# Five token blocks instead of four, a residual stream kept in place, and elementwise work moved between the engines of a two-layer kernel

## The chip, the cores and the metric

One core of one Trainium2 chip runs the whole program. The metric is the device time of one launch in microseconds (us). It is compared before and after a change; the notation is TensorE = PE, VectorE = DVE, ScalarE = ACT, GpSimd = POOL, SyncE = SP.

## What is computed

The input is 1024 tokens of width 512, in f32. The reference, cut to its core:

```python
xn = layernorm(x)
up, delta = xn @ up_w.T, xn @ gate_w.T - local_point          # S = 128
out = up @ lao.T
for m in 1..6: out += (delta**m / m! * up * (m <= 4 or abs(delta) <= 2.5)) @ fuse[m].T
x = x + out + (silu(xn @ g.T) * (xn @ u.T)) @ down.T          # F = 1248
x = x + xn @ W_base.T + b_base + sparse_lora_experts(xn)      # 8 experts, rank 16
xn = layernorm(x)
xs, gate = split(xn @ W_in.T)                                 # 1024 + 1024 channels
u = silu(conv4(xs) + conv_b)                                  # causal, 4 taps, along the tokens
ts, B, C = rms(split(u @ W_x.T))                              # 32, 16, 16
dt = softplus(ts @ W_dt.T + b_dt)
state[t] = state[t-1] * exp(dt * A) + dt * u * B[t]           # 1024 channels x 16 states
y = (sum_n(state * C) + u * D) * silu(gate)
x = x + y @ W_out.T + xn @ w1.T + b1 + lora(xn)
```

So "layer 0" is the Taylor expansion, the gated FFN and the experts; "layer 1" is the state-space scan and a linear branch. All but the convolution and the scan treats every token alone.

## The kernel before

Channels lie on the 128 partitions and tokens on the free axis, so each dense product is a chain of 128x128 weight tiles against a moving operand of as many columns as a block has tokens. The tokens go through in blocks, `SIZES = (256, 256, 256, 256)` (L15), and the weights are streamed from HBM anew for every block: 512 KB chunks through a ring of four slots, `ring` (L338), and two-slot buffers `down_sb` and `gate_sb`. SP issues these loads in the order in which PE will use them (L490 to L513); a chunk is issued when the one four places ahead of it was used.

The order of work is written out by hand for each engine: `TENSOR_ORDER` (L68), `VECTOR_ORDER` (L119), `SCALAR_ORDER` (L169) and `GPSIMD_ORDER` (L222). A word such as `gu:3++/0` is step `gu`, index 3, for the block two after the row's own, in PSUM bank 0 of the four `fr` banks. Each engine works through its list strictly in that order and waits on semaphores. The dense work of the next block is threaded between the scan steps of the current one. Every step that opens a bank first waits until the last use of this bank is read out (`free`, L524).

The steps that matter here:

- Layer 0. `xsum0`, `mean0`, `sqsum0`, `var0` are the layer norm: sums over the four 128-channel slices (`add_up`, L756 on DVE and L1131 on POOL), a matmul with 1/512, subtraction (L791), squares on ACT, and a product with 1/std (L798 on DVE, L1161 on POOL). `router`, `lora`, `experts`, `loraout` are the experts. `updelta` (L985) and `power` (L826 on DVE for the first block, L1162 on POOL for the others) make the six Taylor terms, `tay` multiplies them. `gu:0..9` and `down:0..9` are the FFN, `base` the linear part. `x1` (L850) adds the accumulator (banks `acc`) to `x_in` and writes `x_sb`.
- Layer 1 ahead of the scan. `mean1`, `var1`, then `winx:0..3` (projection), `conv:0..3` (L858 on DVE for the first block, with operands in SBUF; L1174 on POOL for the others, with `tap` on ACT making the products), `csilu`, `wx`, `rms`, `ct`, `dx:0..3` (a 128x128 tile for each 128 channels, giving the argument of the softplus), `dt_a` and `dt_c` (L1068, L1082, L1194: the softplus, as max(x,0) + log(1+exp(-|x|)) with a correction), `g:0..3` (gate). `ffn1` and `keepx` (L880): the linear branch of layer 1, which is read out into a third residual buffer `xres`.
- The scan. For each of 2 channel groups times 16 states (a unit): `exp` on ACT (L1114) writes dA into PSUM, `bu` on POOL (L1225) the input, `sc` on DVE (L907) scans 128x512 pieces, `tp` on PE (L711) turns each 128x512 piece with four transposes, `st` on DVE (L922) multiplies by C and adds into `yacc`. A block of 256 tokens has 32 units, 64 pieces.
- Afterwards `yt`, `fin`, `wout` (output projection, in the same accumulator banks) and `out` (L929), and the store.

The scan on DVE reads dA from PSUM and bu from SBUF. `wx` is computed for 128 rows: rows 64 and up hold a second copy of the first 64.

Of the kernel before, what the change touches and what calls it, by code (L numbers as in the profile page):

```python
# [36 lines left out]
RX = 16  # L37
LORA_SCALE = 2.0
# [38 lines left out]
    experts+ gu:7+/0 loraout+ gu:8+/1 down:2+ down:3+ gu:9+/2 g:1/3 down:4+ dx:2/3 down:5+ dx:3/0 tp:0/3 tp:1/1
    down:6+ tp:2/1 tp:3/3 down:7+ g:2/1 tp:4/2 tp:5/3 tay:0+ g:3/0 tp:6/1 tp:7/2 tp:8/3 tp:9/0 tp:10/1 down:8+
    tp:11/0 tp:12/1 tp:13/2 down:9+ tay:1+ tp:14/0 tp:15/1 tay:2+ tp:16/0 tp:17/1 tp:18/2 tp:19/3 tay:3+ tp:20/0
    mean1+/1 tp:21/2 tp:22/3 tp:23/0 mean0++/2 var1+ tp:24/0 tp:25/1 var0++ tp:26/0 winx:0+/2 winx:1+/0  # L80
    router++/1 tp:27/2 tp:28/3 updelta++/1 lora++/0 ffn1+ experts++ winx:2+/1 winx:3+/0 tp:29/1 tp:30/2 tp:31/3
# [1246 lines left out]
```

## Time and profile before

| | us |
|---|---|
| median of 3 runs | 844.77 (843.91 to 845.65) |
| the profiled execution's own time | 844.89 |
| its span, first to last instruction | 843.1 |
| PE busy | 735.8 (87%) |
| POOL busy | 608.3 (72%) |
| DVE busy | 591.2 (70%) |
| ACT busy | 507.1 (60%) |
| HBM read | 86.91 MB, 106 GB/s over the span |

The shares are means over very different stages: until the first block reaches its scan, DVE and POOL have little to do, and behind the last block's dense products PE has little to do. A reader therefore cuts the span at the starts of the scans and reads each stretch by itself. PE's busy time is a union of modelled, overlapping matmuls; its rate is read better from the starts of consecutive groups of matmuls.

### The profile page before, as it was taken

How to read it: one execution, taken by the hardware profiler on the slowest of the kernel's cores; microseconds unless marked ns; L12 is line 12 of the kernel's file. 1: busy time of each engine (PE TensorE's matmuls, PEld its weight loads, DVE VectorE, ACT ScalarE, POOL GpSimd, SP SyncE). 2: the span in 40 equal slices, each digit the busy share in tenths (PEclk: the TensorE clock that was granted, in tenths of full speed). 3: DMA queues.
4: the chain of work that ended last, by engine and by line, in shares of the span. 5: the costliest groups of instructions: out<-in, count | busy, mean ns of one | idle time of the engine just before them, and what ended most of it. 6: DMA issues, size and time to landing. Idle time of an engine off the chain costs nothing. (4 is left out here: it accounts for less than half of the span.)

```text
span 843.1 us, 12430 instructions
## 1 busy us (share of the span) xinstructions
PE 735.8 (87%) x3684; PEld 632.2 (75%) x3684; DVE 591.2 (70%) x790; ACT 507.1 (60%) x1230; POOL 608.3 (72%) x494
## 2 busy tenths in 40 slices
...
GB/s 206 118 120 152 197 82 71 193 158 111 211 83 32 88 150 40 260 79 169 144 129 73 113 137 148 130 100 163 117 59 72 172 83 26 50 0 1 2 0 25
DMA packets 34866, 89.87 MB, mean 107 GB/s; under 512 B 3489, under 2 KB 8929, under 8 KB 34801
## 3 DMA queue, kind: packets, MB, share of 16 engines
q1 hardware_dynamic: 28640, 76.93, 27.1%
...
HBM read 86.91 MB, written 2.16 MB: 106 GB/s over the span
## 5 line engine op out<-in xcount | busy, mean ns | idle before, releaser
L907 DVE TENSOR_TENSOR_SCAN hs<-dA,bu 128x512 f32<-128x512 f32 x256 | 301.3, 1210 | 52.0 <-POOL bu L1225 20.5
L1225 POOL TENSOR_TENSOR bu<-du,Bb 128x1024 f32<-128x1024 f32 x128 | 302.2, 2363 | 23.1 <-DVE hs L907 22.4
L1114 ACT ACTIVATE dA<-dt,negA 128x255 f32<-128x255 f32 x512 | 220.1, 464 | 121.9 <-DVE hs L907 119.1
L558 PE MATMUL fr<-xn,ring 128*128 128x256 f32 x992 | 226.2, 386 | 2.3 <-issue 2.3
L561 PE MATMUL fr<-cst,hs 128*128 128x128 f32 x1024 | 159.3, 306 | 65.1 <-DVE hs L907 30.8
L558 PEld LDWEIGHTS fr<-xn,ring 128*128 128x128 f32 x992 | 190.2, 194 | 29.0 <-issue 3.0
L561 PEld LDWEIGHTS fr<-cst,hs 128*128 128x128 f32 x1024 | 134.4, 158 | 90.3 <-issue 39.6
L922 DVE SCALAR_TENSOR_TENSOR yacc<-fr,ct,yacc 128x512 f32<-128x512 f32 x240 | 167.9, 739 | 15.1 <-PE fr L561 14.3
L1142 POOL TENSOR_TENSOR h<-h,sig 128x256 f32<-128x256 f32 x40 | 29.3, 735 | 87.8 <-ACT sig L955 47.1
L558 PE MATMUL acc<-h,down_sb 128*128 128x256 f32 x320 | 74.5, 379 | 0.0
L558 PE MATMUL acc<-z,ring 128*128 128x256 f32 x256 | 61.4, 396 | 5.2 <-DVE x_sb L856 3.3
L558 PEld LDWEIGHTS acc<-h,down_sb 128*128 128x128 f32 x320 | 59.3, 190 | 7.3
L848 DVE TENSOR_TENSOR h<-gcl,fr 128x256 f32<-128x256 f32 x40 | 16.8, 421 | 67.7 <-PE acc L558 66.7
L558 PE MATMUL fr<-xn,gate_sb 128*128 128x256 f32 x256 | 60.9, 393 | 0.0
L558 PEld LDWEIGHTS acc<-z,ring 128*128 128x128 f32 x256 | 49.8, 199 | 13.8 <-DVE x_sb L856 4.0
L558 PEld LDWEIGHTS fr<-xn,gate_sb 128*128 128x128 f32 x256 | 50.2, 199 | 7.3 <-DVE yacc L922 0.2
L1181 POOL TENSOR_TENSOR cv<-cv,pr 128x512 f32<-128x512 f32 x36 | 45.8, 1273 | 3.4
L558 PE MATMUL acc<-q,ring 128*128 128x256 f32 x192 | 44.1, 379 | 0.0
L951 ACT ACTIVATE sig<-gcl 128x256 f32<-128x256 f32 x40 | 16.3, 408 | 44.3 <-DVE gcl L845 43.6
L558 PEld LDWEIGHTS acc<-q,ring 128*128 128x128 f32 x192 | 35.9, 190 | 4.6
L1197 POOL TENSOR_TENSOR ee<-ww,ee 128x512 f32<-128x512 f32 x16 | 20.4, 1274 | 22.5 <-ACT ww L1089 22.5
L1188 POOL TENSOR_TENSOR u<-cv,cs 128x512 f32<-128x512 f32 x16 | 20.8, 1303 | 18.8 <-ACT cs L955 18.8
(125 smaller groups left out, 897.0 us busy)
## 6 DMA issues: line engine op xcount, KB each, us to landing
ring<-chunks SPq DMA_DIRECT2D x88, 512.0 KB, 3.3
...
Bb<-bcast ACTq DMA_DIRECT2D x16, 512.0 KB, 5.6
ring<-res SPq DMA_DIRECT2D x12, 512.0 KB, 4.3
...
out_t<-xres ACTq DMA_DIRECT2D x4, 512.0 KB, 3.9
x_in<-x_t ACTq DMA_DIRECT2D x3, 512.0 KB, 4.2
```

The source lines that it names most:

```text
L558: return nc.tensor.matmul(out, w, x, start=start, stop=stop, skip_group_check=True)
L561: return nc.tensor.matmul(out, x, ident, start=True, stop=True, is_transpose=True, skip_group_check=True)
L848: V.tensor_tensor(h[:, i % 3, 0:tb], gcl[:, at % 3, 0:tb], psum(s, i, c)[:, TB:TB + tb], ALU.mult).then_inc(s_gup, 1)
L907: V.tensor_tensor_scan(hs[:, K % NHS, cols], dA[p % 2][:, :], bu[:, K % NBU, cols], 0.0, ALU.mult, ALU.add).then_inc(s_scan, 1)
L922: V.scalar_tensor_tensor(y, psum("tp", i, c)[:, :], ct[:, c % 2, tc, n:n + 1], y, ALU.mult, ALU.add).then_inc(s_stt, 1)
L951: A(out, src, ACT.Exp, scale=-1.0).then_inc(sem_, 1)
L1114: m = A(dA[p % 2][:, d * tb + 1:(d + 1) * tb], dt[:, j, 1:tb], ACT.Exp, scale=negA[:, j, n:n + 1])
L1142: TT(hh, hh, sig[:, i % 3, 0:tb], ALU.mult).then_inc(s_h, 1)
L1181: TT(cv2, cv2, pr[:, tap, :, 0:tb], ALU.add).then_inc(s_pa, 1)
L1188: TT(u[:, 2 * i:2 * i + 2, 0:tb], cv[:, 2 * (i % 2):2 * (i % 2) + 2, 0:tb], cs[:, :, 0:tb], ALU.mult).then_inc(s_u, 1)
L1197: TT(ee[:, :, 0:tb], ww[:, :, 0:tb], ee[:, :, 0:tb], ALU.subtract).then_inc(s_ec, 1)
L1225: TT(b, du[:, jg * JG:(jg + 1) * JG, 0:tb], Bb[:, n:n + 1, 0:tb].to_broadcast([P, JG, tb]), ALU.mult).then_inc(s_bu, 1)
```

## The change

- Blocks of 128, 256, 256, 256 and 128 tokens: five passes over the weights instead of four.
- One buffer `xx` of four slots takes the place of `x_in`, `x_sb` and `xres`: `x1` writes over its input, `keepx` is gone, `ffn1` opens the accumulation that `wout` continues, and `out` adds bias and residual in one operation. The next blocks' inputs are loaded far ahead. `xn1` gets two slots.
- On DVE the two additions of `add_up` become one reduction into a buffer of its own, `sm0` or `sm1`. Blocks 0 and 1 make their layer-norm sums on DVE, blocks 2 to 4 on POOL. The product with 1/std is always on DVE and reads 1/std from PSUM.
- `power` is always on DVE, seven operations that read delta and |delta| from PSUM (the step `keep` goes); `updelta` on ACT makes two operations instead of three.
- The softplus: b_dt enters the `dx` product as row 64 of `wdt` against a row of ones in `ssm`; ACT takes one |x| over both halves from PSUM and no max; DVE does max(x,0) + log in one operation from PSUM; POOL has three operations left of four.
- `conv` of blocks 0, 1 and 2 is on DVE (before: block 0), of blocks 3 and 4 on POOL with `tap` on ACT.
- The four orders are written anew, with layer 0 running up to two blocks ahead of the scan. Banks of `mean`, `updelta`, `wx` and `dx` are held until DVE has read them.

The diff, cut to its core:

```diff
-SIZES = (256, 256, 256, 256)
+SIZES = (128, 256, 256, 256, 128)
+POOL_CONV = (False, False, False, True, True)
...
 TENSOR_ORDER = (
     """
-    ab:0+/0 mean0+/0 var0+ ab:1+/1 ab:2+/0 router+/1 updelta+/0 lora+/1 experts+ gu:0+/0 gu:1+/1 gu:2+/0 gu:3+/1
...
+    ab:0+/0 mean0+/1 var0+ router+/0 updelta+/1 gu:0+/0 lora+/2 experts+ gu:1+/3 gu:2+/0 gu:3+/1 gu:4+/0 gu:5+/2
...
+    lora++/0 experts++ gu:0++/2 gu:1++/3 down:9+ tay:3+ loraout+ gu:2++/2 mean1+/3 base++ gu:3++/0 var1+
+    gu:4++/1 winx:0+/2 winx:1+/3 winx:2+/2 winx:3+/3 down:0++ down:1++ gu:5++/0 g:0+/1 gu:6++/2 gu:7++/1 wx+/3
+    down:2++ rms+ down:3++ ct+/0 g:1+/3 dx:0+/0 gu:8++/2 gu:9++/0 dx:1+/3 down:4++ down:5++ dx:2+/1 dx:3+/3
+    loraout++ down:6++ down:7++ g:2+/0 down:8++ down:9++
...
-        x_in = sb("x_in", [P, KH, TB])
-        x_sb = sb("x_sb", [P, KH, TB])
+        xx = sb("xx", [P, 4, KH, TB])
...
                 if s in ("mean0", "mean1"):
-                    eng.wait_ge(s_rstd[int(s[-1])], 2 * c + 1)
+                    eng.wait_ge(s_xn[int(s[-1])], c + 1)
                 elif s == "updelta":
-                    eng.wait_ge(s_uds, 3 * c + 3)
+                    eng.wait_ge(s_pow, 7 * c + 7)
                 elif s == "dx":
-                    eng.wait_ge(s_xb, NP * c + i + 1)
+                    eng.wait_ge(s_m, NP * c + i + 1)
...
-            def add_up(src, sq, tb, sem_, n):
-                V.tensor_tensor(sq[:, 0:2, 0:tb], src[:, 0:2, 0:tb], src[:, 2:4, 0:tb], ALU.add).then_inc(sem_, 1)
-                dve.wait_ge(sem_, n + 1)
-                V.tensor_tensor(sq[:, 0, 0:tb], sq[:, 0, 0:tb], sq[:, 1, 0:tb], ALU.add).then_inc(sem_, 1)
+            def add_up(src, sm, tb, sem_):
+                V.tensor_reduce(sm[:, 0:tb], src[:, :, 0:tb].rearrange("p k t -> p t k"), AX_X,
+                                ALU.add).then_inc(sem_, 2)
...
                 elif s == "power":
-                    V.tensor_scalar(keep[:, 0:tb], keep[:, 0:tb], THD, None, ALU.is_le).then_inc(s_pow, 1)
+                    size, delta = psum("updelta", 0, c)[:, 0:tb], psum("updelta", 0, c)[:, TB:TB + tb]
                     for g in range(G):
-                        V.tensor_tensor(q[:, g, 0:tb], q[:, g - 1, 0:tb] if g else up[:, 0:tb], delta[:, 0:tb],
-                                        ALU.mult).then_inc(s_pow, 1)
+                        V.scalar_tensor_tensor(q[:, g, 0:tb], delta, nlp[:, :], q[:, g - 1, 0:tb] if g else up[:, 0:tb],
+                                               ALU.add, ALU.mult).then_inc(s_pow, 1)
...
-                elif s == "keepx":
-                    for mt in range(KH):
-                        V.scalar_tensor_tensor(xres[:, c % 2, mt, 0:tb], out_tile(mt, tb), vec(V_B1 + mt),
-                                               x_sb[:, mt, 0:tb], ALU.add, ALU.add).then_inc(s_keepx, 1)
+                elif s == "dt_c":
+                    dve.wait_ge(s_ln, 2 * at + 1)
+                    V.scalar_tensor_tensor(dt[:, 2 * i:2 * i + 2, 0:tb], halves(psum("dx", i, c), TB)[:, :, 0:tb], 0.0,
+                                           gs[:, :, 0:tb], ALU.max, ALU.add).then_inc(s_m, 1)
...
-                    for d in range(2):
-                        x, b = psum("dx", i, c)[:, d * TB:d * TB + tb], vec(V_BDT + 2 * i + d)
-                        A(ee[:, d, 0:tb], x, ACT.Abs, bias=b).then_inc(s_e, 1)
-                        m = A(xb[:, d, 0:tb], x, ACT.Relu, bias=b)
+                    A(ee[:, :, 0:tb], halves(psum("dx", i, c), TB)[:, :, 0:tb], ACT.Abs).then_inc(s_e, 1)
...
-                elif s in ("var0", "var1"):
-                    l = int(s[-1])
-                    xn, rstd = (xn0, xn1)[l][:, :, 0:tb], (rstd0, rstd1)[l][:, 0:tb]
-                    pool.wait_ge(s_rstd[l], 2 * c + 2)
-                    TT(xn, xn, rstd.unsqueeze(1).to_broadcast([P, KH, tb]), ALU.mult).then_inc(s_xn[l], 1)
-                elif s == "power":
...
-                    TT(xb[:, :, 0:tb], xb[:, :, 0:tb], gs[:, :, 0:tb], ALU.add).then_inc(s_m, 1)
```

## Rows read from the trace of the kernel before

**Rows 1.** Stretches cut at scan starts: us, busy PE PEld DVE ACT POOL, clock, DMA, GB/s.

```profile
0.00:187.30 187.30, 169.34 (x735) 142.41 (x736) 54.61 (x125) 58.01 (x127) 34.78 (x36) 0.96 0.42 144
187.30:618.00 430.70, 416.18 (x2237) 367.21 (x2236) 346.50 (x444) 319.40 (x797) 397.39 (x317) 0.99 0.37 125
618.00:702.40 84.40, 65.92 (x330) 53.19 (x329) 68.11 (x81) 63.60 (x158) 76.23 (x62) 0.88 0.24 82
702.40:764.60 62.20, 37.10 (x175) 31.00 (x174) 59.15 (x70) 39.49 (x90) 57.16 (x48) 0.75 0.08 26
764.60:822.80 58.20, 34.58 (x167) 28.04 (x165) 57.30 (x66) 26.56 (x61) 40.20 (x32) 0.71 0.00 1
822.80:843.10 20.30, 12.73 (x48) 10.37 (x48) 5.52 (x10) 0.00 (x0) 2.49 (x2) 0.75 0.08 26
```

**Rows 2.** PE's timeline: start us, length, line, operation, shape, count.

```profile
159.38 1.85 PE L558 MATMUL fr<-resw,xn 128*128 128x8 f32 x16
161.09 3.27 PE L558 MATMUL fr<-xn,ring 128*128 128x256 f32 x14
...
165.71 3.62 PE L558 MATMUL fr<-xn,ring 128*128 128x256 f32 x16
169.16 1.03 PE L558 MATMUL fr<-ssm,wdt 128*128 128x256 f32 x4
...
213.41 1.04 PE L561 MATMUL fr<-cst,hs 128*128 128x128 f32 x8
214.28 1.03 PE L558 MATMUL acc<-h,down_sb 128*128 128x256 f32 x4
```

**Rows 3.** The stretch of block 0's second layer norm, columns as in Rows 1.

```profile
104.50:116.00 11.50, 4.43 (x9) 2.46 (x10) 6.69 (x8) 2.89 (x4) 3.35 (x4) 0.54 0.27 95
```

**Rows 4.** DMA: two dense stretches, the weight queue, its largest issue group.

```profile
4.00:14.00 10.00, 3.63 (x9) 1.67 (x10) 3.88 (x8) 2.31 (x5) 0.00 (x0) 1.00 1.02 371
...
160.00:185.00 25.00, 25.00 (x124) 22.14 (x124) 3.65 (x16) 12.26 (x26) 11.42 (x10) 1.00 0.60 211
...
q1 hardware_dynamic: 28640, 76.93, 27.1%
...
ring<-chunks SPq DMA_DIRECT2D x88, 512.0 KB, 3.3
```

**Rows 5.** DVE's groups by form: count, busy us, mean ns, idle us before and releaser.

```profile
L907 DVE TENSOR_TENSOR_SCAN hs<-dA,bu 128x512 f32<-128x512 f32 x256 | 301.3, 1210 | 52.0 <-POOL bu L1225 20.5 <-ACT dA L1114 13.7 <-issue 8.1
...
L889 DVE TENSOR_SCALAR gg<-fr 128x512 f32<-128x512 f32 x16 | 10.9, 679 | 7.7 <-PE fr L558 7.7
...
L884 DVE SCALAR_TENSOR_TENSOR xres<-acc,resw,x_sb 128x256 f32<-128x256 f32 x16 | 6.6, 474 | 7.0 <-PE acc L558 7.0
...
L798 DVE TENSOR_TENSOR xn<-xn,rstd 128x1024 f32<-128x1024 f32 x2 | 2.5, 1226 | 2.9 <-ACT rstd L984 2.9
```

**Rows 6.** DVE's convolution by line: duration ns min/median/max, first and last start.

```profile
L869 DVE SCALAR_TENSOR_TENSOR cv<-xpad,resw,cv x24: 476/480/2587, 122.4 to 140.9; 128x256 f32<-128x256 f32 x24
...
L874 DVE TENSOR_SCALAR cv<-cv x4: 426/1375/1395, 124.9 to 141.5; 128x512 f32<-128x512 f32 x4
```

**Rows 7.** POOL's groups by form, columns as in Rows 5.

```profile
L1225 POOL TENSOR_TENSOR bu<-du,Bb 128x1024 f32<-128x1024 f32 x128 | 302.2, 2363 | 23.1 <-DVE hs L907 22.4 <-issue 0.2
...
L1181 POOL TENSOR_TENSOR cv<-cv,pr 128x512 f32<-128x512 f32 x36 | 45.8, 1273 | 3.4
...
L1198 POOL TENSOR_TENSOR xb<-xb,gs 128x512 f32<-128x512 f32 x16 | 20.4, 1272 | 0.0
...
L1183 POOL TENSOR_SCALAR cv<-cv 128x512 f32<-128x512 f32 x12 | 17.8, 1487 | 1.1
...
L1161 POOL TENSOR_TENSOR xn<-xn,rstd 128x1024 f32<-128x1024 f32 x6 | 14.3, 2377 | 3.3 <-ACT rstd L984 3.3
...
L1169 POOL TENSOR_TENSOR q<-q,delta 128x256 f32<-128x256 f32 x15 | 11.0, 733 | 1.2
```

**Rows 8.** The end of PE's timeline, columns as in Rows 2; in brackets idle before and releaser.

```profile
829.10 8.85 PE L558 MATMUL acc<-z,ring 128*128 128x256 f32 x32 [1.39 <-issue]
```

More of the change, by code:

```diff
@@ L37 @@
 RX = 16
+ONE = 64
 LORA_SCALE = 2.0
@@ L75 @@
-    """,
-    """
[L77 to L81, printed above, removed]
@@ L115 @@
[L115 to L116 removed]
+    ab:0+/0 mean0+/1 var0+ router+/0 updelta+/1 gu:0+/0 lora+/2 experts+ gu:1+/3 gu:2+/0 gu:3+/1 gu:4+/0 gu:5+/2
+    gu:6+/3 base+ down:0+ down:1+ tay:0+ gu:7+/0 gu:8+/1 down:2+ down:3+ tay:1+ gu:9+/2 mean0++/3 down:4+
+    down:5+ tay:2+ ab:1+/0 down:6+ down:7+ var0++ ab:2+/0 ab:3+/1 ab:4+/2 down:8+ router++/0 updelta++/1
@@ new lines @@
+    down:4+ tp:3/0 tp:4/2 tp:5/3 gu:5+/0 tp:6/2 tp:7/3 gu:6+/0 tp:8/2 tp:9/3 down:5+ gu:7+/0 tp:10/2 tp:11/3
+    down:6+ gu:8+/0 tp:12/2 tp:13/3 down:7+ gu:9+/0 tp:14/2 tp:15/3 down:8+ tp:16/0 tp:17/2 g:0/3 var0++ tp:18/0
+    tp:19/2 down:9+ tp:20/0 tp:21/3 router++/1 updelta++/0 lora++/1 tp:22/2 experts++ tp:23/3 ffn1- g:1/0 dx:2/1
+    tp:24/2 dx:3/0 tp:25/3 wout:0- tp:26/2 tp:27/3 wout:1- tp:28/2 wout:2- tp:29/2 wout:3- tp:30/3 tp:31/2
+    mean1+/1 base++ yt:0/0 loraout++ yt:1/0 var1+ gu:0++/2 winx:0+/0 winx:1+/1 winx:2+/0 winx:3+/1 down:0++
@@ L165 @@
-    sc:56 st:51 st:52 st:53 st:54 st:55 sc:57 sc:58 sc:59 st:56 st:57 st:58 sc:60 st:59 sc:61 sc:62 sc:63 st:60
-    st:61 st:62 st:63 fin:2 fin:3 out
+    xsum0+ mean0+ sqsum0+ var0+ router+ power+ gu:0+ experts+ xsum0++ gu:1+ gu:2+ gu:3+ gu:4+ gu:5+ gu:6+
+    mean0++ gu:7+ gu:8+ sqsum0++ ab:1+ gu:9+ ab:2+ var0++ ab:3+ ab:4+ router++ gu:0++ gu:1++ x1+ xsum1+ power++
+    gu:2++ mean1+ experts++ sqsum1+ var1+ conv:0+ conv:1+ gu:3++ conv:2+ gu:4++ conv:3+ g:0+ gu:5++ rms+ gu:6++
+    g:1+ dt_c:0+ gu:7++ dt_c:1+ gu:8++ gu:9++ g:2+ dt_c:2+
@@ new lines @@
+    st:31 gu:3++
+    """,
+    """
+    sc:0 sc:1 fin:2- sc:2 sc:3 gu:4+ sc:4 sc:5 fin:3- st:0 st:1 st:2 sc:6 st:3 st:4 st:5 sc:7 sc:8 gu:5+ st:6
+    st:7 sc:9 sc:10 gu:6+ st:8 st:9 sc:11 sc:12 sc:13 gu:7+ st:10 st:11 sc:14 sc:15 sc:16 sc:17 gu:8+ sc:18
+    sc:19 st:12 st:13 sc:20 gu:9+ mean0++ st:14 st:15 st:16 st:17 sc:21 sc:22 sc:23 g:0 st:18 var0++ st:19 st:20
+    st:21 x1+ router++ power++ experts++ st:22 st:23 sc:24 sc:25 sc:26 g:1 sc:27 st:24 st:25 sc:28 sc:29 st:26
+    st:27 st:28 sc:30 sc:31 st:29 dt_c:2 out- mean1+ st:30 st:31 dt_c:3 fin:0 fin:1 var1+ gu:0++ sc:32 conv:0+
```

469 lines of the change are left out of this document (237 added, 232 removed).

## Prediction

> **What bounds the kernel now.** I first read the span in stretches cut at the starts of scans, since a mean over 843 us hides the limits [rows 1]. Until 187.3 us no scan runs: DVE is busy for 54.6 us, POOL for 34.8, PE for 169. From there to 618 PE is busy for 416 of 430.7 us at a clock of 0.99, POOL for 397, DVE for 347: PE is full, and what it lacks in one place it can't make up. Behind 618 the dense work runs out (PE 66 of 84 us, then 37 of 62). POOL is busiest in the first of these stretches (76 of 84.4); from 702 to 823 DVE is, with 59.15 of 62.2 and 57.3 of 58.2 us, some 97%. The last 20.3 us are the end of the last block, with DVE at 5.5. So three limits follow one another: PE with nothing to scan, PE beside the scan, DVE with POOL close behind.
>
> Second I read PE's rate from starts of groups [rows 2]. Sixteen instructions of 256 columns take 169.16 - 165.71 = 3.45 us, 216 ns each. Each 128x128 f32 weight tile is two of them (a `gu` step, eight tiles, is one such group), so 0.432 us. Eight transposes of 128 columns take 0.87 us, 109 ns each. Sixteen with only 8 columns take 1.71 us, 107 ns: this is the floor that the weight load sets. So a tile of 128 columns costs between 0.214 and 0.218 by these rows, and I take 0.22: half of 256 columns, nothing lost. That is the point on which the smaller blocks rest.
>
> Last, prices on DVE and POOL by form [rows 5, 7]: a DVE operation on 512 elements takes 0.68 us, on 1024 1.23, so 0.41 for 256 and 0.27 for 128; one with a scalar and two tensors 0.474 for 256.
>
> **Part 1: the way to the first scan.** Counted in `TENSOR_ORDER` ahead of the first transposes there are 403 tiles before: 403 x 0.432 = 174 us, with about 8 for norms, router and LoRA 182. They began at 213.4 [rows 2], so 31 us were lost: the start, and the second layer norm of block 0, where PE did 4.4 us of work in 11.5 at a clock of 0.54 [rows 3], the 1.2 GHz level for nearly all of it. After the change the same point comes behind 155 tiles of 256 columns and 265 of 128: 67 + 58 + 8 = 133 us. I put the loss at 20: the layer norm now has block 1's `base`, `gu:3` and `gu:4` between its steps, and the start stays (about 15), with some 5 for weights that come late. First transposes: 153. The first scan was 26 us ahead of its transposes, as a backlog on PE lay between; in the new list only 18 us of PE work lie between the second `dx` and the transposes, and the chain behind it, half as wide, I take as 10 us. So the first scan starts at about 133 - 18 + 20 + 10 = 145 to 147; I take 147, 40 earlier.
>
> The weights: a tile is 64 KB, so 0.22 us each asks for about 295 GB/s, where the densest stretch moved 371 [rows 4]. The ring looks three chunks ahead, 3 x 1.76 = 5.3 us against a landing time of 3.3. This holds without a stall if nothing else is queued; three `wdt` transfers for one sit ahead of it on SP, and its queue is in order. Bounds: nothing, and 27 us, if block 0's 250 tiles (16.4 MB) came at the 211 GB/s of a long dense stretch [rows 4]; the forecast has 5. All in all the queue moves 77 MB x 5/4 = 96 MB [rows 4], 120 GB/s, no bound.
>
> **Part 2: PE full, blocks 0 and 1 in the scan.** From the first transposes to those of block 2 the new list has 517 tiles of 256, 48 of 128, 384 transposes and some 7 us of others: 223 + 10.6 + 42 + 7 = 283 us. At the fill of rows 1, 97 to 99%, 286: block 2's transposes at 439. PE's sum over the whole program hardly changes: five passes are 939 x 0.432 + 626 x 0.22 = 543 us against 1252 x 0.432 = 541.
>
> **Part 3: what DVE gets.** Before: 591.2 us. Added: convolution of blocks 1 and 2, each 24 x 0.48 + 4 x 0.43 = 13.3 undisturbed [rows 6], block 0's shrinking from 13.2 to 8: +21. `power` on every block, 7 x 0.474 x 3 + 7 x 0.32 x 2 = 14.5 instead of 3: +11.5. The softplus step, 12 x 0.68 + 8 x 0.41: +11.4. The norm products, 6 x 1.23 + 4 x 0.68 less 2.5: +7.6. Merged sums for two blocks, eight reductions in place of eight additions: 4 x 1.23 + 4 x 0.68 - 4.8 = +2.8. `keepx` goes: -6.6 [rows 5]. `out` with a scalar: +2. A fifth pass of small operations: +8. Sum 649. The scans stay at 301 [rows 5] and their multiplications as they are, pieces being 512 wide in both. Shared out along `VECTOR_ORDER`: 52 before the first scan, 262 until block 2's, 335 from there.
>
> POOL loses the fourth softplus operation (-20.4), the norm products (-14.3), the powers (-18, of which 11 are L1169) and the convolutions of two blocks less a short one (-30, from 45.8 + 17.8 for three) [rows 7], and gains about 18 in 32 more units and small operations: some 543 instead of 608. ACT loses a max and a third of the taps and gains smaller exponentials and sigmoids: about even, and no bound at 319 of 431 us [rows 1].
>
> **Part 4: from block 2 to the end.** Block 2's scan has 141 us on DVE, 145 on POOL, 136 on PE. Where two were that close before, the fuller one ran at 90% (POOL, 618 to 702) to 97% [rows 1]; I take 95%: 145/0.95 = 153. Blocks 3 and 4: 189 on DVE without the tail, at 97% 195. The tail was 20.3, of which 8.85 were 16 `wout` tiles of 256 [rows 8]; 16 tiles of 128 at half rate are 7, and `out` shrinks: 16. Span 439 + 153 + 195 + 16 = 803. The profiled execution took 844.89 with a span of 843.1, 1.8 more, and is 0.1 above the median of 844.77. Forecast 805 us, 40 less.
>
> **New waits.** In DVE's queue `dt_c` waits for ACT's logarithm with scans behind it; ACT needs three operations of about 0.6 us before. POOL's softplus waits for it in turn, and PE's bank for both. Between a `dx` and the next use of its bank the new list has 3.5 to 33 us of PE work, in block 4 1.3 to 6, where PE isn't the limit; the powers hold theirs with 6.4 to 26 us behind, 0.9 in block 4. I cost them at nothing up to some 3 us each, five times, which the range holds. The input loads go off ACT's wait for `x1`, a gain that nothing on the path needs.
>
> **Rivals.** *DVE never starves* (0.25). If layer 0 running two blocks ahead leaves DVE something to do all along, its sum alone counts: 147 + (649 - 52 - 5)/0.97 + 16 = 773, 775 us. For it: POOL, which was at 92% beside PE, falls to about 70% there. Against: DVE then has 262 us in 292 and still waits for transposes in PE's order.
>
> *The shared path of DVE and POOL* (0.08), slower. An operation of DVE with both tensors in SBUF is held while POOL works: the 24 convolution steps take 0.48, but one took 2.587, and three of the four maxima 1.375 to 1.395 instead of 0.426 [rows 6], so 0.95 to 2.1 more, about one operation of POOL (2.36 for `bu`, 1.27 for a narrower one [rows 7]). Before, all of these stood ahead of the scan, where POOL is mostly idle. Now 56 of them stand amid scans. At 0.95 each this is 53 us, less the 30 that DVE has spare beside PE: +23, 828 us. At 2.1 it is 118 - 30 = +88, 893. It decides from (39 + 30)/56 = 1.2 each on. Against it: while DVE is in a convolution no piece is scanned, so POOL fills its two `bu` buffers and then stops; only the first few steps of a series meet it. The forecast has DVE's spare time for this.
>
> The Trainium skill, page SBUF — State Buffer, section Who interferes with whom, states this as an exclusive lock: a DVE instruction with two SBUF inputs is blocked for the whole of a GpSimd instruction that reads SBUF. By that rule each of the 56 could wait a whole `bu`, the 893 above; the trace agrees with its number for one, 2.587, and shows 480 as the median.
>
> *The narrow blocks don't keep PE fed* (0.1). If weights come at the 144 GB/s of the first stretch [rows 1], block 0's 16.4 MB take 114 us instead of 55: 805 + 59 = 864. At 211 it is 828. For it: PE drops to half clock in a gap [rows 3], which makes a gap dearer. Against: 371 GB/s and the short landing.
>
> [...]
>
> **From this to the numbers.** The forecast's own case has 0.5 and reaches from 785 to 830 by its bounds (PE's start 0 to 27 us, waits up to 15, block 2 at 90 or 97%). Beyond it 0.25 lie at about 775, 0.18 in the two slower rivals, 0.07 in banks or orders that cost in ways I don't see. The range 770 to 842 leaves out less than 2 in 10. A measurement of this kernel can tell about 0.2% (1.7 us) from no change. Faster 0.86, within 0.02, slower 0.12, the last from the upper halves of both slower rivals and of what is unseen.
>
> **What would show it.** Right: first scan at 140 to 155, scan of block 2 at 430 to 450, DVE busy for 640 to 660 us and POOL for 535 to 550, PE at full clock up to some 450 us, DVE at 95% and more behind, a tail of about 16. Wrong: a first scan behind 165 with weight loads as releasers of PE; L869 and L874 of the new convolution with medians over 1.2 us; DVE under 90% behind block 2's start; PE idle for banks in the stretch that should be full.

## The result and the profile after

The changed kernel takes **833.64 us** (median of 4 runs, 832.84 to 834.79), the kernel before 844.81 (843.91 to 845.65): a ratio of 0.9874, with an interval of 0.9859 to 0.9888. That is 11 us faster where 40 were forecast; 833.64 lies inside the range of 770 to 842. The profiled execution took 834.43 us with a span of 832.6.

First the busy times, on the first part of the page of the changed kernel:

```profile
PE 736.9 (89%) x4310; PEld 655.4 (79%) x4310; DVE 646.8 (78%) x933; ACT 528.6 (63%) x1438; POOL 544.6 (65%) x534
```

DVE was forecast at 649 and POOL at 543. The work of these two was counted right; the miss is in when it runs. So the second view is the span cut at the scan starts of the five blocks, with the columns of [rows 1]:

```profile
0.00:153.80 153.80, 136.77 (x849) 124.27 (x850) 52.29 (x139) 57.12 (x162) 26.12 (x41) 0.98 0.63 202
153.80:267.60 113.80, 105.64 (x548) 92.10 (x547) 96.09 (x137) 80.60 (x245) 67.02 (x61) 0.96 0.40 133
267.60:452.40 184.80, 183.01 (x1029) 163.18 (x1028) 164.94 (x233) 123.76 (x304) 131.19 (x117) 1.00 0.40 134
452.40:610.40 158.00, 144.62 (x938) 130.38 (x937) 140.20 (x189) 120.25 (x308) 142.64 (x125) 0.98 0.42 142
610.40:753.90 143.50, 106.65 (x602) 93.22 (x600) 128.68 (x158) 103.77 (x285) 124.43 (x120) 0.77 0.25 85
753.90:818.10 64.20, 52.23 (x312) 45.21 (x312) 60.53 (x74) 43.07 (x138) 51.78 (x71) 0.87 0.12 42
818.10:832.60 14.50, 8.01 (x40) 7.07 (x40) 4.07 (x9) 0.00 (x0) 1.41 (x2) 0.70 0.07 19
```

The first scan starts at 153.8 instead of 187.3 [rows 1], 33.5 us earlier. From there to the last scan's end it took 635.5 us before and takes 664.3 now: 28.8 of the 33.5 are given back. The place is the second row. Block 0 has 128 tokens, and its scan lasts 113.8 us. Cut at its block starts, the trace of before gives, in the same view, this row for its first block of 256:

```profile
187.30:369.50 182.20, 173.64 (x922) 153.21 (x921) 141.15 (x184) 136.82 (x340) 164.66 (x119) 0.97 0.36 118
```

So half the tokens take 62% of the time. In block 0's stretch PE is busy for 93% and DVE for 84%. Its length varies: in six profiled executions whose program is the same up to block 1's scan (the changed kernel and five of the runs below) it took 110.9 to 113.8 us. This is the row of `x_tay3`, which leaves work out only behind it:

```profile
155.00:265.90 110.90, 103.44 (x546) 90.59 (x545) 97.21 (x138) 80.21 (x245) 67.15 (x61) 0.97 0.42 137
```

The four shorter ones (110.9 to 111.5) had a granted clock of 0.97 there, the two of 113.5 and 113.8 one of 0.95 and 0.96. Part 2 of the prediction reaches from the first transposes to those of block 2, and that stretch has this row:

```profile
158.90:459.30 300.40, 290.45 (x1581) 256.66 (x1581) 264.36 (x373) 205.78 (x549) 199.88 (x178) 0.98 0.40 133
```

PE is busy for 96.7% of it.

The forecast's new costs on DVE, in the groups by form of the changed kernel [columns as in rows 5]:

```profile
L907 DVE SCALAR_TENSOR_TENSOR cv<-xpad,resw,cv 128x256 f32<-128x256 f32 x48 | 25.1, 590 | 4.1 <-ACT xpad L1056 4.1
...
L926 DVE SCALAR_TENSOR_TENSOR dt<-fr,gs 128x512 f32<-128x512 f32 x12 | 8.1, 677 | 3.6 <-ACT gs L1120 3.6
...
L912 DVE TENSOR_SCALAR cv<-cv 128x512 f32<-128x512 f32 x8 | 6.3, 782 | 0.3
...
L796 DVE TENSOR_REDUCE sm<-sq 128x256 f32<-128x1024 f32 x2 | 3.9, 1944 | 0.1
L796 DVE TENSOR_REDUCE sm<-xx 128x256 f32<-128x1024 f32 x2 | 3.9, 1926 | 0.0
```

The softplus costs the 0.68 that was taken. A convolution step amid scans takes 590 ns in the mean against 480 [rows 6], the operation that takes a maximum 782 against 426 undisturbed: 48 x 0.11 + 8 x 0.35 = 8 us in all for the shared path, where the slow rival needed 69 before it decided. The merged sums are the term with a wrong price: 1.94 us for 256 tokens, not 1.23.

Last, the start. Here are the DMA issues of SP in the timeline of the changed kernel, and what TensorE waited for until 30 us (in total, times, longest):

```profile
3.91 0.79 SPq L543 DMA_DIRECT2D wdt<-res  x1
4.74 3.95 SPq L546 DMA_DIRECT2D w<-chunks  x2
8.73 0.94 SPq L524 DMA_DIRECT2D ring<-chunks  x2
```

```profile
PE fr L595 <- DMA resw<-res: 6.1, 1, 6.1
PE fr L592 <- DMA ring<-chunks: 6.1, 1, 6.1
PE fr L592 <- DVE sm L796: 3.3, 2, 2.6
```

TensorE waits 6.1 us for the first chunk of the ring, which SP issues only at 8.73. Ahead of it stands the row of b_dt (L543), 4 KB in 1024 strided pieces of 4 bytes.

### The profile page after: what moved, and what is told of

Its sections match the earlier page's. It is cut to its first block, busy times and chain, and to the rows that moved or that the text cites. A ratio compares the mean times of both kernels' runs of the same rounds, so it can differ in the third digit from the quotient of the medians.

```text
span 832.6 us, 14475 instructions
## 1 busy us (share of the span) xinstructions
PE 736.9 (89%) x4310; PEld 655.4 (79%) x4310; DVE 646.8 (78%) x933; ACT 528.6 (63%) x1438; POOL 544.6 (65%) x534
## 4 chain that ended last, share of the span: by engine, by line
PE 47%; POOL 12%; DVE 7%; issue 6%; ACT 3%; DMA 2%; ACTq 0%; DVEq 0%; POOLq 0%
PE fr L592 22%; PE acc L592 17%; PE fr L595 9%; POOL bu L1240 8%; DVE hs L949 3%; DVE yacc L964 2%; DMA bcast<-ssm 1%; ACT dA L1148 1%; POOL cv L1198 1%; DMA Bb<-bcast 1%; POOL bu L1245 1%; POOL z L1251 0%; POOL u L1205 0%; ACT cv L1053 0%; POOL cv L1200 0%
## 5 line engine op out<-in xcount | busy, mean ns | idle before, releaser
L1240 POOL TENSOR_TENSOR bu<-du,Bb 128x1024 f32<-128x1024 f32 (+1 forms) x160 | 308.4, 1929 | 75.7 <-DVE hs L949 70.2
L1148 ACT ACTIVATE dA<-dt,negA 128x255 f32<-128x255 f32 (+1 forms) x640 | 243.7, 420 | 81.8 <-DVE hs L949 76.3
L592 PE MATMUL fr<-xn,ring 128*128 128x256 f32 (+1 forms) x1240 | 234.3, 347 | 15.9 <-DMA ring<-chunks 6.1
L1176 POOL TENSOR_TENSOR h<-h,sig 128x256 f32<-128x256 f32 (+1 forms) x50 | 31.1, 625 | 105.4 <-ACT sig L997 69.6
L592 PE MATMUL acc<-h,down_sb 128*128 128x256 f32 (+1 forms) x400 | 76.9, 340 | 1.8 <-DMA down_sb<-down_w 1.2
L592 PE MATMUL fr<-xn,gate_sb 128*128 128x256 f32 (+1 forms) x320 | 62.1, 350 | 0.9 <-DVE yacc L964 0.4
L592 PE MATMUL acc<-z,ring 128*128 128x256 f32 (+1 forms) x320 | 61.0, 347 | 1.0 <-POOL z L1251 1.0
L1155 ACT ACTIVATE hprev<-hs 128x4 f32<-128x4 f32 x128 | 24.5, 201 | 38.8 <-DVE hs L949 35.1
L592 PE MATMUL acc<-q,ring 128*128 128x256 f32 (+1 forms) x240 | 44.6, 337 | 0.0
L907 DVE SCALAR_TENSOR_TENSOR cv<-xpad,resw,cv 128x256 f32<-128x256 f32 (+1 forms) x72 | 33.1, 528 | 9.3 <-ACT xpad L1056 9.3
```

The costliest lines, as they stand in the source:

```text
L592: return nc.tensor.matmul(out, w, x, start=start, stop=stop, skip_group_check=True)
L907: V.scalar_tensor_tensor(cv[:, j % 4, 0:tb], xp[:, d, tap:tap + tb], vec(V_CW + KC * j + tap), cv[:, j % 4, 0:tb], ALU.mult, ALU.add).then ...
L1148: m = A(dA[p % 2][:, d * tb + 1:(d + 1) * tb], dt[:, j, 1:tb], ACT.Exp, scale=negA[:, j, n:n + 1])
L1155: A(hprev[:, jg * JG:(jg + 1) * JG, n:n + 1], last, ACT.Copy).then_inc(s_save, 1)
L1176: TT(hh, hh, sig[:, i % 3, 0:tb], ALU.mult).then_inc(s_h, 1)
L1240: TT(b, du[:, jg * JG:(jg + 1) * JG, 0:tb], Bb[:, n:n + 1, 0:tb].to_broadcast([P, JG, tb]), ALU.mult).then_inc(s_bu, 1)
```

## The experiments

All start from the changed kernel; the kernel before took 844.4 to 845.9 in the same series. Two theories stood at first. P: until block 2's scan the program goes at TensorE's pace, and the miss is TensorE's own waits. D: the 58 us of DVE work that now stand behind the first scan ate the gain. When both had failed, two more: I, the fixed orders of two engines are interlocked, so that each one's gap becomes a wait of the other; and C, a chain of block 1's own steps sets the stretch, whatever the load.

### The start: the row of b_dt, and what else is queued

`e_row` puts b_dt into a row of the gate array that is zero anyway, when the arrays are laid out; one transfer then loads the whole of `wdt`.

```diff
-                    for lo, hi in ((0, ONE), (ONE + 1, P)):
-                        sp.dma_start(wdt[lo:hi, :, :], ...)
-                    sp.dma_start(wdt[ONE:ONE + 1, :, :], b_dt.rearrange("p j -> j p").unsqueeze(0), ...)
+                    sp.dma_start(wdt[:, :, :], gate_w[:, :, H:H + P].rearrange("j p m -> p j m"))
...
+        gate_w[j, ONE, H:] = a[_L1A + "b_dt"][P * j:P * (j + 1)]
```

> The changed kernel with the row of b_dt laid into the gate weights' array ahead of the launch, so that one transfer loads the whole step matrix and the transfer of 1024 strided pieces of 4 bytes is gone. Theory P: TensorE's wait of 6.05 us for the first chunk of the ring shrinks by 3 to 5, all that follows is earlier by it: 829 to 831 us. Theory D, and the rival that the three early input transfers of 512 KB alone hold the queue: 833 to 834.

**828.03 us** (826.36 to 830.99) against 845.29, ratio 0.9802 (0.9773 to 0.9832): 5.6 us less than the changed kernel, and below it beyond the intervals. The edit also merges the two other loads of `wdt` into one, which no run tests by itself. The stretch from 4 to 14 us, first of the changed kernel, then of `e_row` (columns as in [rows 1]):

```profile
4.00:14.00 10.00, 3.11 (x11) 1.94 (x11) 3.84 (x7) 2.33 (x6) 0.00 (x0) 1.00 0.96 138
```

```profile
4.00:14.00 10.00, 2.61 (x9) 1.43 (x9) 3.84 (x7) 2.33 (x6) 0.00 (x0) 1.00 1.00 357
```

The DMA engines are as busy in both, 0.96 and 1.00, but move 138 GB/s with the 4-byte pieces and 357 without; before, it was 371 [rows 4]. The input transfers stand in both, so they are not the cause. What TensorE waits for until 40 us in `e_row`:

```profile
PE fr L590 <- DMA resw<-res: 6.6, 1, 6.6
PE fr L587 <- DVE sm L791: 3.3, 2, 2.6
PE fr L587 <- issue: 1.5, 1, 1.5
PE acc L587 <- DMA ring<-chunks: 1.1, 1, 1.1
```

The 6.1 are gone and 1.1 come later. The profiled execution of `e_row` is the slowest of its four (830.99 us), and its first scan comes at 151.7, only 2.1 us earlier than in the changed kernel; four later runs that carry this edit had their first transposes at 153.2 to 154.3, against 158.9 in the changed kernel.

The Trainium skill, page DMA: Bandwidth & Descriptors, section Rules for kernel authors, says that a strided last dimension becomes one descriptor per element and should be laid out contiguously. By that rule this row was a cost to be foreseen; the trace agrees: in the first 30 us the changed kernel has 1296 packets under 512 bytes, `e_row` 301, and in the rows above 138 GB/s stand against 357.

`e_front` also moves w1, `wdt` and two inputs behind the first chunks:

```diff
+                    if c == 0 and i in (2, 4):     # step down: w1 here, wdt at i == 8
+                        sp.dma_start(w1[:, 2 * k:2 * k + 2, :]..., chunks[F1 + k])
...
-    xload++ ab:0- mean0- var0- ...   gu:9- var0 ...   csilu:3- skip:6- ...
+    ab:0- mean0- var0- ...   gu:9- xload+ var0 ...   csilu:3- xload++ skip:6- ...
```

> The row of b_dt laid into the gate weights, and besides it the step matrix and w1 loaded behind the second, fourth and eighth down weights of block 0, and the inputs of blocks 2 and 3 loaded behind the first block's gates, so that the ring's first chunks stand ahead of all of it. With the row alone the first weights no longer held TensorE and the program took 828.0 us. If the first weights' place is the whole of the start: no further gain, 827 to 829 us. If the weights of 2.5 MB that are moved back also slow the chunks behind (the 1.05 us that TensorE then waited at 35 us): 1 to 2 us, 826 to 827.

829.21 us (826.19 to 830.57) against 845.32: no further gain. The first scan came at 149.3 instead of 151.7, block 1's at 263.0 instead of 263.9.

### Two additions instead of one reduction

```diff
-                V.tensor_reduce(sm[:, 0:tb], src[:, :, 0:tb].rearrange("p k t -> p t k"), AX_X, ALU.add)
+                V.tensor_tensor(sq[:, 0:2, 0:tb], src[:, 0:2, 0:tb], src[:, 2:4, 0:tb], ALU.add)
+                V.tensor_tensor(sm[:, 0:tb], sq[:, 0, 0:tb], sq[:, 1, 0:tb], ALU.add)
```

> The changed kernel with VectorE's sums over four slices as two additions again instead of one reduction over a strided view. Theory P: the eight sums take 0.7 and 1.1 us instead of 1.02 and 1.94, four of them stand on the chain ahead of the first scan: 2 to 5 us less, 829 to 832 us. Rival: an addition of two SBUF tensors is held by GpSimd's accesses, as the reduction is not, and the two come out even or worse: 833 to 836 us.

837.68 us (834.16 to 839.68) against 845.29: on the rival's side, and above its 833 to 836. By the intervals it can't be told from the changed kernel (ratio 0.9874 to 0.9943 against 0.9859 to 0.9888). The second addition in `e_adds` (duration ns min/median/max, first and last start):

```profile
L798 DVE TENSOR_TENSOR sm<-sq x8: 291/358/1374, 7.4 to 190.4; 128x128 f32<-128x128 f32 x4, 128x256 f32<-128x256 f32 x4
```

Where GpSimd is idle the pair is cheaper. Amid the scan of block 0 the second one took 1.37 us both times, beside a `bu`, and the pairs 2.04 and 2.33 against 1.93 and 1.95 for the reductions. Ahead of the scan the 0.45 us that were saved end in the same wait for the ring. So no run shows that the reduction, though dearer than forecast, costs the program anything. Why the median was some 4 us above the changed kernel is not explained; two of them lie between the scans of blocks 1 and 2, where no sum is changed.

### Taking load from one engine, then from two

These leave work out, to see which engine a stretch hangs on. `x_taps`, `x_tay` and `x_both`:

```diff
-                    for tap in range(KC - 1):
+                    for tap in range(0 if c else KC - 1):                 # x_taps (block 0 keeps its taps)
...
-                        for mt in range(KH):
+                        for mt in range(1 if c in (1, 2) else KH):        # x_tay
```

> The changed kernel without the three multiply-adds of the convolution on VectorE in blocks 1 and 2 (48 instructions of about 0.5 us, some 25 us of VectorE; the output lacks these taps). Theory P (until block 2's scan the program goes at TensorE's pace, and what the forecast missed are TensorE's own waits there): the scan of block 2 starts 2 to 8 us earlier, the program takes 826 to 832 us. Theory D (VectorE's added work amid the scans is what ate the gain): block 2's scan 18 to 25 us earlier, 809 to 816 us.

> The changed kernel with three quarters of the Taylor matmuls left out in blocks 1 and 2 (42 tiles of 256 columns, 18 us of TensorE; the output lacks those terms). Theory P: block 2's scan starts 12 to 18 us earlier, and as the limits behind it are unchanged the program takes 816 to 823 us. Theory D: the place on TensorE is not what counts, 0 to 4 us, 830 to 834 us.

> Both left out at once: the convolution's multiply-adds on VectorE and three quarters of the Taylor matmuls, in blocks 1 and 2. Alone, each shortened the stretch from the first scan to block 1's (113.8 us) by only 3.3 to 3.6 us. Theory I (there TensorE and VectorE are interlocked by their two fixed orders, each one's gap is filled by a wait for the other): the stretch shrinks by more than the two together, 10 to 18 us, to 96 to 104 us. Theory C (one chain of block 1's own steps, layer norm to softplus, with ScalarE and GpSimd in it, sets the stretch, whatever the load): by 4 to 7 us, to 107 to 110 us.

833.34 us (832.2 to 834.25), 832.89 (832.18 to 833.87) and 832.93 (830.88 to 834.07). None of them is a gain. Block 0's scan in the three, in this order (columns as in [rows 1]):

```profile
155.40:265.90 110.50, 103.28 (x546) 90.50 (x545) 83.53 (x114) 79.92 (x244) 66.55 (x61) 0.97 0.42 140
```

```profile
156.80:267.00 110.20, 89.57 (x463) 75.39 (x462) 95.69 (x137) 79.74 (x245) 67.13 (x61) 0.95 0.42 141
```

```profile
154.10:262.60 108.50, 89.30 (x462) 75.40 (x461) 83.23 (x113) 79.46 (x244) 66.36 (x61) 0.95 0.44 143
```

DVE loses 12.6 us, or PE 16.1, or both, and the stretch is 3.3, 3.6 and 5.3 shorter than in the changed kernel, whose profiled execution was the longest of those six. Against the 110.9 of `x_tay3` it is 0.4, 0.7 and 2.4, and `x_all3` below, the same program as `x_both` up to there, took 110.1. D falls with the first and P with the second. The third is far from the 10 to 18 of theory I; whether it is the 4 to 7 of theory C or next to nothing can't be told. What PE waited for there, first in the changed kernel, then in `x_tay`:

```profile
PE fr L592 <- issue: 4.0, 1, 4.0
PE fr L592 <- DVE xn L835: 1.6, 1, 1.6
```

```profile
PE fr L595 <- DVE hs L949: 5.7, 6, 1.5
PE fr L592 <- issue: 4.0, 1, 4.0
PE fr L592 <- DVE xn L835: 3.4, 2, 1.8
PE fr L595 <- DVE dt L926: 3.3, 1, 3.3
```

Free time on PE turns into waits for steps that stand in DVE's queue: scans, a norm, a softplus.

`x_tay3` and `x_all3` do the same one stretch on, with `c == 3` and `c in (1, 2, 3)` in the second line of the diff (`x_all3` with the first line, too):

> The changed kernel with three quarters of the Taylor matmuls of block 3 left out (21 tiles, 9 us of TensorE, 5.2 of them between the scans of blocks 1 and 2, where TensorE was busy for 183 of 184.8 us; the output lacks those terms). If TensorE alone is the bound there: block 2's scan starts 4 to 6 us earlier relative to block 1's, and the program takes 826 to 830 us. If DVE's order holds it as it did in block 0's scan: 0 to 2 us, 831 to 834.

> The convolution's multiply-adds left out on VectorE in blocks 1 and 2, and three quarters of the Taylor matmuls in blocks 1 to 3 (output without them). Between the scans of blocks 1 and 2 (184.8 us), where either relief alone gave 0.3 to 0.5, TensorE then has 5 us less and VectorE 11 less. Theory I (the two orders are interlocked, with less than 1 us of slack between them): both together give what TensorE lost, 4 to 6 us, 179 to 181 us for this stretch. Theory C (a chain through ScalarE and GpSimd, as in block 0's scan, is right behind): 0 to 2 us.

835.35 us (832.25 to 837.23) and 829.60 (828.04 to 831.76). Blocks 1 and 2 in `x_tay3`, then in `x_all3`:

```profile
265.90:450.20 184.30, 178.77 (x1006) 158.54 (x1006) 164.68 (x233) 123.86 (x304) 130.97 (x117) 1.00 0.40 134
450.20:611.80 161.60, 145.08 (x919) 130.34 (x918) 140.40 (x189) 120.01 (x308) 142.68 (x125) 0.95 0.43 139
```

```profile
267.10:448.70 181.60, 178.78 (x1008) 158.90 (x1007) 154.02 (x210) 124.03 (x305) 130.48 (x117) 1.00 0.40 134
448.70:608.10 159.40, 146.23 (x920) 131.29 (x919) 140.25 (x190) 120.15 (x308) 142.84 (x125) 0.94 0.42 141
```

In the stretch where PE was busy for 183.0 of 184.8, 4.2 us less of PE give 0.5, no more than the scatter. With DVE relieved as well they give 3.2, between the 0 to 2 of theory C and the 4 to 6 of theory I, and PE is at 98% again. So there DVE's queue stands right behind PE; part is given back in the next stretch.

### Behind block 2's scan

`x_pool` leaves out GpSimd's additions, `x_late3` also six power steps and three quarters of the Taylor matmuls of blocks 3 and 4:

```diff
-                        TT(cv2, cv2, pr[:, tap, :, 0:tb], ALU.add).then_inc(s_pa, 1)
...
-                    for g in range(G):
+                    for g in range(1 if c > 2 else G):                    # x_late3
-                        for mt in range(KH):
+                        for mt in range(1 if c in (3, 4) else KH):        # x_late3
```

> GpSimd's three additions of the convolution left out in blocks 3 and 4 (24 instructions, some 23 us of GpSimd; output without these taps). In the 158 us from block 2's scan to block 3's GpSimd was busy for 143, as much as TensorE (145) and VectorE (140). If GpSimd is the bound there: 8 to 12 us less in that stretch, 820 to 826 us. If the three hold one another in their orders: 0 to 3 us, 831 to 834 us.

> All three engines relieved behind block 2's scan: GpSimd's additions of the convolution, six of VectorE's seven power steps and three quarters of the Taylor matmuls left out, in blocks 3 and 4 (some 23 us of GpSimd, 5 of VectorE, 15 of TensorE). Interlock: the 366 us from block 2's scan to the end shrink by 4 to 10 us, more than with GpSimd's part alone; 823 to 830 us. If chains of single steps set the place: by less than 3.

831.88 us (830.50 to 836.51) and 828.94 (828.40 to 831.75). Block 2's stretch in `x_pool`:

```profile
453.10:609.60 156.50, 146.36 (x938) 132.05 (x937) 138.07 (x189) 119.82 (x308) 127.80 (x113) 0.97 0.43 144
```

GpSimd lost 14.8 us, the stretch 1.5; PE, the fullest now, is at 94%. In `x_late3`, from block 2's scan to the last scan's end, 365.7 us became 362.1, between the less than 3 of chains and the 4 to 10 of the interlock. Of these 3.6, block 2's stretch has 3.5 (158.0 to 154.5), where PE lost 4.7 and stays at 91%: a bound by the fullest engine at that share fits as well.

The last pair takes 0.43 us from each accumulation of y on DVE, in blocks 3 and 4 (`x_st34`) or 1 and 2 (`x_st12`):

```diff
-                        V.scalar_tensor_tensor(y, psum("tp", i, c)[:, :], ...)
+                        m = P if c in (3, 4) else JG * P
+                        V.scalar_tensor_tensor(y[:, 0:m], psum("tp", i, c)[:, 0:m], ...)
```

> VectorE's accumulation of y narrowed from 512 to 128 columns in blocks 3 and 4 (92 instructions of 0.74 us, about 0.43 less each, some 40 us; the output lacks three quarters of these sums). It lies in the 208 us from block 3's scan to the last one's end, where VectorE was busy for 189 and the other three for 139 to 176. If VectorE is the bound there, as the forecast had it: 25 to 40 us less, 794 to 808 us. If the orders hold one another as ahead of it: 4 to 12 us, 822 to 830 us.

> The same in blocks 1 and 2 (124 instructions, some 53 us of VectorE; the output lacks these sums), in the 343 us from block 1's scan to block 3's, where VectorE was busy for 305 and TensorE for 328. If TensorE and the orders set the place: 0 to 8 us less in these 343 us, 826 to 834 us. If VectorE's load does after all: 20 to 40, 794 to 814 us.

826.96 us (822.82 to 832.09) and 831.53 (830.60 to 833.41). The last two blocks in `x_st34`, then blocks 1 and 2 in `x_st12`:

```profile
610.00:747.90 137.90, 103.19 (x606) 91.39 (x606) 107.11 (x158) 101.83 (x282) 124.03 (x120) 0.81 0.27 89
747.90:809.90 62.00, 50.23 (x309) 42.79 (x307) 50.97 (x73) 43.91 (x141) 51.27 (x71) 0.92 0.13 43
```

```profile
267.30:450.70 183.40, 182.18 (x1028) 162.97 (x1027) 143.57 (x232) 124.24 (x304) 130.50 (x117) 1.00 0.41 135
450.70:606.10 155.40, 144.03 (x940) 131.53 (x939) 120.61 (x190) 119.38 (x308) 142.34 (x125) 0.98 0.43 145
```

31 us less of DVE in the last two blocks give 7.8, and 41 us less in the two ahead of them 4.0. So "DVE full at 97%" was not the limit there either. What took its place is not told apart: with DVE relieved GpSimd is the fullest engine of block 3's stretch, at 124.03 of 137.90 us (90%), and PE that of blocks 1 and 2, at 99 and 93%.

### Moving steps in the orders

Each of these keeps the work and changes places in block 0's scan. `e_pow`, `e_dt`, `e_powdt` and `e_tay` stand on top of `e_row`.

```diff
-  PE: winx:3+/1 ... gu:1++/1 updelta++/3                 (e_bank: banks 1 and 3 exchanged from here on)
+  PE: winx:3+/1 ... gu:1++/3 updelta++/1
-  DVE: x1+ sc:7 xsum1+ gu:0++ sc:8 st:5 router++ st:6 mean1+ ... power++ st:18 sc:20 st:19 sc:21 rms+   (e_chain)
+  DVE: x1+ xsum1+ gu:0++ sc:7 st:5 mean1+ sc:8 sqsum1+ router++ ... st:18 sc:20 rms+ power++
-  PE: gu:1++/1 updelta++/3      DVE: sc:17 gu:1++ ... st:17 power++ st:18 sc:20 st:19 sc:21 rms+        (e_pow)
+  PE: updelta++/3 gu:1++/1      DVE: sc:18 power++ gu:1++ ... st:17 st:18 sc:20 rms+
-  ACT: dt_a:0 exp:24- save:22- exp:25- dt_c:0            DVE: st:22 sc:25 st:23 dt_c:0+                 (e_dt)
+  ACT: dt_a:0 dt_c:0 exp:24- save:22- exp:25-            DVE: st:22 dt_c:0+ sc:25 st:23
-  PE: tp:0/2 tay:0+ tp:1/1 tay:1+ tp:2/1 tp:3/2 var0++ tay:2+ tp:4/1 tay:3+    DVE: var0++ st:4 sc:6 x1+   (e_tay)
+  PE: tay:0+ tay:1+ tp:0/2 tay:2+ tp:1/1 tay:3+ tp:2/1 tp:3/2 var0++ tp:4/1    DVE: x1+ xsum1+ var0++ st:4 sc:6
```

> The changed kernel with banks 1 and 3 exchanged from the second gate step of block 2 on, so that this step takes a bank that is free and doesn't wait 4.0 us for ScalarE's copies of the last input projection. Theory I: half of it is given back to another wait, 830 to 833 us, the stretch 2 to 3 us shorter. Theory P (TensorE's gaps are what it lacks): 4 us and the half clock behind it come back, 827 to 829.5 us. Theory C: nothing, 833 to 835 us.

> The changed kernel with block 1's own steps moved ahead in the orders: VectorE does the sums, the centring, the scaling and the product behind the RMS norm ahead of router, powers and some scans, TensorE the variance and ScalarE its logarithm and the RMS step earlier. The work is the same. Theory C: the 18 us from block 1's residual to its scaled norm shrink by 3 to 5, the product by 3 more, the stretch to block 1's scan by 5 to 8: 826 to 830 us. Theory I: what is moved back comes late for the other engine, 0 to 3 us, 831 to 835 us.

> With the row of b_dt in the gate weights' array (828.0 us by itself), and block 2's powers ahead of block 1's RMS product instead of in front of it: TensorE does updelta of block 2 before the second gate step, in a bank that is free, ScalarE and VectorE do the powers some 8 us earlier, so that the product behind the RMS norm is no longer behind seven power steps. Theory C (block 1's own chain sets when its scan starts, and from there on the program takes a fixed 565 us): the product 3 to 5 us earlier, block 1's scan as much, 823 to 826 us. Theory I: given back to other waits, 827 to 830.

> With the row of b_dt in the gate weights' array, and block 1's softplus ahead in the orders: ScalarE does the logarithms of both pairs right behind their exponentials and the second pair ahead of a gate step, VectorE the two additions of the softplus ahead of one scan or two accumulations. Theory C: the 24 us from the first softplus step to the first product with B shrink by 3 to 5, block 1's scan starts as much earlier, 823 to 826 us. Theory I: the scans of block 0 that are moved back hold the end of it instead, 827 to 830.

> Both of the two before. Theory C: the gains add, as they lie on one chain: 6 to 9 us less than with the row alone, 819 to 823 us. Theory I: no more than one of them, 825 to 829.

> With the row of b_dt in the gate weights' array (828.0 us by itself): block 1's Taylor matmuls ahead of most of the first transposes on TensorE, and its residual and sum ahead of block 2's norm on VectorE, so that block 1's own chain starts earlier; the work is the same. Theory C (the chain's start counts): residual 2 to 4 us earlier, block 1's scan as much, 824 to 827 us. Theory I: the first pieces of block 0 come later instead, and it is even, 827 to 831 us.

`e_bank` took 833.76 us (832.39 to 834.88), `e_chain` 847.15 (846.29 to 848.74), slower than the kernel before (ratio 1.0028, 1.0016 to 1.0039). On top of `e_row`: `e_pow` 829.66 (829.18 to 832.40), `e_dt` 829.96 (826.75 to 830.50), `e_powdt` 831.05 (830.60 to 833.13), `e_tay` 835.75 (833.63 to 836.05). No move won anything: `e_pow`, `e_dt` and `e_front` can't be told from `e_row` (826.36 to 830.99), and block 0's scan took 115.1, 115.8 and 116.2 us in `e_pow`, `e_dt` and `e_powdt` against 112.2 there. `e_tay` lost 7.7 us against `e_row`, and `e_chain` 13.5 against the changed kernel. What PE waited for in block 0's scan shows it best, the largest rows of `e_bank`, `e_chain`, `e_pow` and `e_tay` in this order:

```profile
PE fr L592 <- DVE yacc L964: 5.5, 1, 5.5
```

```profile
PE fr L568 <- DVE q L847: 4.8, 1, 4.8
PE fr L568 <- issue: 4.0, 1, 4.0
PE acc L568 <- ACT q L1009: 3.6, 1, 3.6
```

```profile
PE fr L563 <- DVE yacc L935: 5.5, 1, 5.5
```

```profile
PE fr L578 <- DVE xn L821: 7.4, 2, 5.8
```

In `e_bank` the wait of 4.0 for a bank is gone, and the other bank is free 5.5 us late, since its transposes are accumulated behind the convolution in DVE's queue. In `e_chain` the powers come behind the RMS product, and PE waits 4.8 us for the bank that they read and 3.6 for their scaling on ACT. In `e_tay` the norm of block 2 comes later, and PE waits 5.8 for it.

From block 1's scan to the last scan's end there are 550.5 us in the changed kernel, 551.2 in `e_row`, 550.5 in `e_front`, 550.0 in `e_pow`, 550.3 in `e_dt`, 549.7 in `e_powdt`, 548.9 in `e_tay`, 550.5 in `e_bank`, 549.4 in `e_chain`; only `e_adds` differs, with 554.6. So, that run apart, all that is done ahead of block 1's scan counts one to one, and only by when that scan starts.

What holds that start at its last link was moved by no run: GpSimd's order, and the broadcast of B that ACT issues behind block 0's last exponentials. In the changed kernel GpSimd does block 1's second softplus step from 258.23 on, behind block 0's last two inputs, and its state step ends at 263.68. The broadcast was issued and the first `bu` of block 1 began thus:

```profile
256.90 0.34 ACTq L1104 DMA_DIRECT2D Bb<-bcast  x1
...
264.38 2.35 POOL L1240 TENSOR_TENSOR bu<-du,Bb 128x1024 f32<-128x1024 f32 x1 [0.69 <-issue]
```

The transfer landed after 7.4 us, 0.1 us ahead of this `bu`. In `e_row`, `e_front`, `e_pow` and `e_tay`, too, the first `bu` begins within 0.2 us of the landing; in `e_dt` and `e_powdt`, which moved the softplus on ACT and DVE alone, GpSimd's own state step ends last. So these moves did not test theory C at its end.

## Why the prediction was wrong

The direction was right and the size was not: 11 us, not 40. By its steps, with 805 as the sum and 834.4 as the time of the profiled execution:

- **Counts.** Right: PE 737 (tiles of 128 columns at half the price: the clock was at 0.98 ahead of the first scan), DVE 646.8 for 649, shared out as 52, 261 and 334 for 52, 262 and 335, POOL 544.6 for 543, the weight queue 95.3 MB for 96. Two errors cancel in DVE's sum: the sums were mis-sized by 4 us, and smaller terms make up for it.
- **Part 1, "the start stays (about 15), with some 5 for weights that come late": +6.** First transposes 158.9 for 153, first scan 153.8 for 147. The text named "three wdt transfers for one" ahead of the ring, and did not look at how one of them is cut up. `e_row` shows that this row was the wait of 6.1 us. (The bound of 27 us for late weights should read 23 by its own figures: 16.4 MB at 211 GB/s are 78 us, where 55 were taken.)
- **Part 2, "at the fill of rows 1, 97 to 99%, 286": +14.** From the first transposes to block 2's there are 300.4 us. The step that failed is taking PE's fill as a property of the stretch, with PE as its bound from end to end. The fill was also misread: 0.99 in [rows 1] is the granted clock, and PE is busy there for 416.18 of 430.70 us, 96.6%; 283 at that fill are 293, which is 7 of the 14. As a mean this fill came out again (96.7%), but PE's work lasted 290 us and not 283, the other 7. By blocks it held for block 1 (99%, at a clock of 1.00) and not for block 0 (93%): to block 1's scan PE was busy for 100.54 of 108.7 us, at a clock of 0.95, so 8.2 us are idle and an estimated 5 (a twentieth of 100.54) are the slower clock. The first block of the kernel before idled as long, 8.6 us, in its 182.2 (the row above), so it looks like a loss of the first block in the scan rather than a share. In block 0's scan, which is shorter than any before, block 1's way from its residual (175) to its first `bu` (264) lasts 89 us, and the end of the stretch waits for that. Leaving out 16 us of PE, 13 of DVE or both changed it by 0 to 5 us, so their load doesn't set it; which link of block 1's way does is argued and not shown.
- **Part 4, "95%" for block 2 and "97%" for blocks 3 and 4: +11, less 1.5 for the tail.** Transposes to transposes 158.1 for 153, then 200.7 for 195, tail 14.5 for 16. In block 2's stretch POOL ran at 90% (PE at 92, DVE at 89, one of the signs of being wrong), in the last two DVE at 91% (189 of 207.7). No relief of a single engine came close to one to one there (GpSimd 15 for 1.5, DVE 31 for 7.8).
- **New waits, "up to some 3 us each".** The one that shows is a bank held by `winx:3` for 4.0 us, and exchanging the banks gave nothing back.
- **Rivals.** The shared path of DVE and POOL exists and costs 8 us of DVE, and leaving out the instructions that it hits gained nothing. The narrow blocks did keep PE fed, at 202 GB/s, once the first chunk was there. DVE starves, against the first: it is busy for 84% of block 0's scan and 89% of block 1's.

Sum: 805 + 6 + 14 + 11 - 1.5 = 834.5.

**What stays open.** That the load of neither PE nor DVE sets block 0's scan is shown, and that the moves by hand there only exchanged one wait for another. Block 1's stretch goes nearly with PE's load once DVE is relieved, and behind block 2's scan a bound by the fullest engine at 90 to 94% fits the runs as well as an interlock. Whether another order on GpSimd, an earlier broadcast of B, a new plan of all four orders, or more than two `bu` buffers and four of `hs`, would let blocks 0 to 2 run at the load of their fullest engine was not tried.

The best version is `e_row`: 828.0 us (826.4 to 831.0), 2.0% below the kernel before, where the change alone is 1.3% below it.
